# Cross attention of a decoder layer: 32 rows per head instead of masked queries, two transposed products per slot

### Which function is being tuned?

```
def _L0_xattn_ref(x, c, Wq, bq, Wk, bk, Wv, bv, Wo, bo):   # N_HEADS 8, CHANNELS 64, K_CH 8
    q = split_heads(_proj(x, Wq, bq))      # (b, 8, 256, 8)
    k = split_heads(_proj(c, Wk, bk))
    v = split_heads(_proj(c, Wv, bv))
    q = _apply_rotary(q_emb, q)
    k = _apply_rotary(k_emb, k)
    scores = jnp.einsum('bhtc,bhsc->bhts', q, k) / math.sqrt(K_CH)
    p_attn = jax.nn.softmax(scores, axis=-1)
    out = jnp.einsum('bhts,bhsc->bhtc', p_attn, v)
    out = out.transpose(0, 1, 3, 2).reshape(b, N_HEADS * K_CH, t_t)
    return _proj(out, Wo, bo)
x = _layernorm(x + _L0_attn_ref(x, ...), axis=-1)
x = _layernorm(x + _L0_xattn_ref(x, ctx_2048, ...), axis=-1)
x = _layernorm(x + _L0_ffn_ref(x, ...), axis=-1)
```

### What was edited?

Each head gets 32 rows of its own in `dense`: 24 rows of high and low parts and a row 25, in which the queries have the negated maxima and the keys have ones. The four rows of four heads stand at partitions 0, 32, 64 and 96. The rows get there through DRAM: six DMAs write the parts into `planes`, and one DMA per b reads them back; the rows of the weight matrices are reordered for this. The head masks and `qbd` go, with `blocks`, and `rope` and `high_parts` of VectorE. A slot has two score products of 24 rows on strip hh and two transposed ones of 25 rows on strip (hh + 2) % 4, for the block before (a whole block behind instead of half a block). The weighted sum is made in every fourth slot, with both halves in one go. Maxima come out negated, and are turned for all eight heads at once. The rotary products move from VectorE to GpSimd, as do the high parts and the output; ScalarE copies the plain projection; biases go in as a table. Values are loaded again into `vin`, and values are added to their bias in one instruction. The pipeline of cross attention runs from 3 blocks ahead to 3 behind (2 and 2 before). Constants are loaded by more DMAs during self attention.

```diff
...
+        late += [(t[16 * i:16 * i + 16, :], d[n][0:8, :].unsqueeze(1).to_broadcast([8, 2, T])) for i in range(8)]
...
+    late += [(planes[k, i, :, 3, :, :].rearrange("h x t -> h (x t)"), spare[i:i + 1, :].to_broadcast([8, 16 * T]))
+             for k in range(2) for i in range(2)]
...
+            def shift_rows(t, b):
+                sp.wait_ge(s_mTc, 2 * t.n + b + 1)
+                sp.sem_inc(s_past_sp, 1)
+                sp.dma_start(dense[24:P:32, t.k, b, 0, :, :].rearrange("p g (c t) -> p (g c) t", c=2),
+                             shiftT[:, b, :]).then_inc(s_shift[b][t.k], 16)
+            def write_planes(t):
+                sp.wait_ge(s_lo, t.n + 1)
+                sp.sem_inc(s_past_sp, 1)
+                if t.since(2):
+                    for b in range(2):
+                        m, v = landed(s_dense[b], t.at(-2))
+                        sp.wait_ge(m, v)
+                        sp.sem_inc(s_past_sp, 1)
+                for r, of in enumerate([(0, 2), (1, 2), (1, 3)]):
+                    for i in range(2):
+                        sp.dma_start(planes[t.k, i, :, r, :, :], parts[:, of[i], :]).then_inc(s_planes[t.k], 16)
+            def dense_rows(t, b):
+                m, v = landed(s_planes, t, 6)
+                sp.wait_ge(m, v)
+                sp.sem_inc(s_past_sp, 1)
+                if t.since(2):
+                    sp.wait_ge(s_ST, 16 * (t.n - 2) + 8 * b + 8)
+                sp.sem_inc(s_past_sp, 1)
+                sp.dma_start(dense[:, t.k, b, :, :, :].rearrange("p i g t -> p i (g t)"),
+                             planes[t.k, :, 4 * b:4 * b + 4, :, :, :].rearrange("i h r (d g) t -> (h r d) i (g t)", g=2)
+                             ).then_inc(s_dense[b][t.k], 16)
...
-            def scores(t, b, h):
+            pe.wait_ge(W["s_turned"], 4)
+            def scores_and_turned(t, u, b, h):
                 g, hh = h // 4, h % 4
-                if h == 0:
-                    pe.wait_ge(s_bd, 2 * t.n + b + 1)
-                c = 16 * t.n + 8 * b + h
-                if t.since(1) or b > 0 or h >= 2:
-                    pe.wait_ge(s_max, c - 1)
-                for tt in range(2):
-                    mm = pe.matmul(psS[h % 2][:, tt, :], qbd[0:96, t.k, b, g, hh, tt * P:tt * P + P],
-                                   dense[0:96, t.k, b, g, 1, :], start=True, stop=True)
-                mm.then_inc(s_S, 1)
-            def shift_turn(t, b, g):
-                pe.wait_ge(s_sh, 4 * t.n + 2 * b + g + 1)
-                if t.since(1) or b > 0 or g > 0:
-                    pe.wait_ge(s_mTc, 4 * t.n + 2 * b + g)
+                turned = (hh + 2) % 4
+                q, j = slice(32 * hh, 32 * hh + 24), slice(32 * turned, 32 * turned + 25)
+                if t is not None:
+                    for half in range(2):
+                        c = 16 * t.n + 8 * b + h
+                        if half == 0:
+                            if h == 0:
+                                m, v = landed(s_dense[b], t)
+                                pe.wait_ge(m, v)
+                            if t.since(1) or b > 0 or h >= 2:
+                                pe.wait_ge(s_max, c - 1)
+                        mm = pe.matmul(psS[h % 2][:, half, :], dense[q, t.k, b, 0, g, half * P:half * P + P],
+                                       dense[q, t.k, b, 1, g, :], start=True, stop=True)
+                        if half == 1:
+                            mm.then_inc(s_S, 1)
+                if u is not None:
+                    for half in range(2):
+                        c = 16 * u.n + 8 * b + h
+                        if half == 0:
+                            if h == 0:
+                                m, v = landed(s_shift[b], u)
+                                pe.wait_ge(m, v)
+                            if u.since(1) or b > 0 or h >= 2:
+                                pe.wait_ge(s_exp, c - 1)
+                        mm = pe.matmul(psT[h % 2][:, half, :], dense[j, u.k, b, 1, g, half * P:half * P + P],
+                                       dense[j, u.k, b, 0, g, :], start=True, stop=True)
+                        if half == 1:
+                            mm.then_inc(s_ST, 1)
+            def shift_turn(t, b):
+                pe.wait_ge(s_max, 16 * t.n + 8 * b + 8)
+                if b == 0:
+                    if t.since(1):
+                        pe.wait_ge(s_mTc, 2 * t.n)
+                    else:
+                        pe.wait_ge(s_vaug, t.n + 1)
+                elif t.at(1).there():
+                    pe.wait_ge(s_vaug, t.n + 2)
+                else:
+                    pe.wait_ge(s_mTc, 2 * t.n + 1)
+                pe.transpose(psN16[0:16, 0:P], negmax[:, b, :], W["ident16"][:, :]).then_inc(s_mT, 1)
+            def weighted(t, b, g):
+                n = 4 * t.n + 2 * b + g
+                pe.wait_ge(s_exp, 4 * n + 4)
                 if b == 0 and g == 0:
-                    if t.at(2).there():
-                        pe.wait_ge(s_swp, t.n + 3)
-                if b == 1 and g == 0 and t.at(1).there():
-                    pe.wait_ge(s_vaug, t.n + 2)
-                pe.transpose(psN16[0:8, 0:P], shift[:, b, g, :, :].rearrange("p h c -> p (h c)"),
-                             W["ident16"][:, :]).then_inc(s_mT, 1)
-            def scores_t(t, b, c):
-                g, st, pr = c // 4, c // 2 % 2, c % 2
-                if not t.since(1) and b == 0 and c == 0:
-                    pe.wait_ge(s_ones, 1)
-                if c % 4 == 0:
-                    m, v = nth(s_shift[b][g], t)
-                    pe.wait_ge(m, v)
-                n = 16 * t.n + 8 * b + c
-                if t.since(1) or b > 0 or c >= 2:
-                    pe.wait_ge(s_exp, n - 1)
-                pe.matmul(psT[c % 2][:, :, :].rearrange("p a t -> p (a t)"), dense[0:97, t.k, b, g, 1, st * P:st * P + P],
-                          qbd[0:97, t.k, b, g, 2 * pr:2 * pr + 2, :].rearrange("p a t -> p (a t)"),
-                          start=True, stop=True).then_inc(s_ST, 1)
-            def weighted(t, b, q):
-                g, st = q // 2, q % 2
-                u = 8 * t.n + 4 * b + q
-                pe.wait_ge(s_exp, 2 * u + 2)
-                if q == 0:
                     pe.wait_ge(s_vaug, t.n + 1)
-                if st == 0 and (t.since(1) or b > 0):
-                    pe.wait_ge(s_U, 4 * t.n + 2 * b + g - 1)
-                for hh in range(4):
-                    mm = pe.matmul(psO[g][32 * hh:32 * hh + 32, 0:T], vaug[:, t.k, b, st, 4 * g + hh, :],
...
-                                   prob[:, q, hh // 2, hh % 2, :], start=(st == 0), stop=(st == 1),
-                                   skip_group_check=True, tile_position=(0, 32 * hh))
+                if t.since(1) or b > 0:
+                    pe.wait_ge(s_U, n - 1)
+                for st in range(2):
+                    for hh in range(4):
+                        mm = pe.matmul(psO[g][32 * hh:32 * hh + 32, 0:T], vaug[:, t.k, 16 * st + 8 * b + 4 * g + hh, :],
+                                       prob[:, g, hh, st, :], start=(st == 0), stop=(st == 1), skip_group_check=True,
+                                       tile_position=(0, 32 * hh))
                 mm.then_inc(s_PV, 1)
...
+                pv, pv2 = it.at(-1), it.at(-2)
                 for n in range(16):
-                    half, c = divmod(n, 8)
-                    if it.there():
-                        scores(it, half, c)
-                    t, b = (it, 0) if half else (pv, 1)
-                    if t.there():
-                        scores_t(t, b, c)
-                    t, b, q = (t, b, c // 2 - 1) if c >= 2 else (pv, half, 3)
-                    if t.there() and c % 2:
-                        weighted(t, b, q)
-                    if n == PE_AT["maxima11"] and pv.there():
-                        shift_turn(pv, 1, 1)
-                    if n == PE_AT["sums0"] and pv.there():
+                    scores_and_turned(it if it.there() else None, pv if pv.there() else None, n // 8, n % 8)
+                    if n == 0 and it.at(2).there():
+                        project_swapped(it.at(2))
+                    if n == 1 and pv2.there():
+                        weighted(pv2, 1, 1)
+                    if n == 2 and it.at(2).there():
+                        project_qk(it.at(2))
+                    if n == 3 and it.there():
+                        project_v(it)
+                    if n == 4 and pv.there():
+                        shift_turn(pv, 1)
+                    if n == 5 and pv.there():
+                        weighted(pv, 0, 0)
+                    if n == 6 and pv2.there():
+                        unorm_turn(pv2, 1)
+                    if n == 8 and pv2.there():
+                        out_turn(pv2)
+                    if n == 9 and pv.there():
+                        weighted(pv, 0, 1)
+                    if n == 10 and pv2.there():
+                        project_o(pv2)
+                    if n == 11 and it.there():
```

(179 more changed lines are left out.)

242 lines of the change are left out of this document (83 added, 159 removed).

### What does the profiler show before the change?

One profiled execution on the slowest core, in us unless ns is written; L12 is line 12 of the kernel. 1 busy time (PEld: TensorE's weight loads), 2 busy tenths in 40 slices (PEclk: granted clock), 3 DMA queues, 4 the chain that ended last, 5 costly groups with the idle time before them and its releaser, 6 DMA issues. The chain is left out here.

```text
span 1191.9 us, 28654 instructions
## 1 busy us (share of the span) xinstructions
PE 1064.8 (89%) x8018; PEld 594.3 (50%) x8018; DVE 935.3 (78%) x2146; ACT 640.5 (54%) x1405; POOL 663.8 (56%) x1223
## 2 busy tenths in 40 slices
PE   2988888874998999999999999999979999999984
PEld 1455444443444545544544544544435566566653
DVE  4888888973777877878878878878848889889882
ACT  1677777751666766766767767766741122212211
POOL 2777777746665676676666666666201342432342
PEclk9999999986999999999999999999989999999998
DMA  2111111211223121111121121111130011011101
GB/s 71 40 58 53 53 53 53 62 55 38 82 74 93 52 55 49 51 56 48 52 56 47 52 56 48 51 53 43 33 98 18 18 36 54 18 54 54 36 18 35
DMA packets 78916, 60.27 MB, mean 51 GB/s; under 512 B 14736, under 2 KB 77584, under 8 KB 78864
## 3 DMA queue, kind: packets, MB, share of 16 engines
q1 hardware_dynamic: 78864, 59.63, 17.2%
HBM read 34.15 MB, written 12.58 MB: 39 GB/s over the span
## 5 line engine op out<-in xcount | busy, mean ns | idle before, releaser
L1155 DVE TENSOR_REDUCE b_rowmax<-b_psS 128x2 f32<-128x512 f32 x512 | 340.4, 685 | 117.1 <-PE b_psS L915 115.0
L1087 ACT ACTIVATE b_prob<-b_psT 128x512 f32<-128x512 f32 x512 | 298.6, 598 | 93.2 <-PE b_psT L947 91.2
L1286 POOL TENSOR_SCALAR b_qbd<-b_dense,w_headmask 96x256 f16<-96x256 f16 x512 | 239.8, 487 | 107.6 <-DMA b_dense<-b_parts 107.6
L915 PE MATMUL b_psS<-b_dense,b_qbd 96*128 96x256 f16 x1024 | 200.3, 277 | 12.4 <-POOL b_qbd L1286 10.7
L947 PE MATMUL b_psT<-b_qbd,b_dense 97*128 97x512 f16 x512 | 195.4, 382 | 1.1 <-DMA b_qbd<-b_shiftT 1.1
L1641 POOL TENSOR_TENSOR c_h<-c_h,c_key 128x512 f32<-128x512 f32 x64 | 79.2, 1270 | 201.2 <-DVE c_key L1590 201.2
L961 PE MATMUL b_psO<-b_prob,b_vaug 128*32 128x256 f32 x2048 | 163.6, 391 | 0.2 <-ACT b_prob L1087 0.2
L1515 ACT ACTIVATE c_th<-c_psG 128x512 f32<-128x512 f32 x64 | 38.2, 597 | 206.4 <-PE c_psG L1458 206.4
L915 PEld LDWEIGHTS b_psS<-b_dense,b_qbd 96*128 96x128 f16 x1024 | 79.5, 98 | 106.2 <-issue 65.2
L1469 PE MATMUL c_psD<-w_wd,c_h 128*128 128x256 f32 x512 | 116.5, 387 | 9.0 <-POOL c_h L1641 9.0
L733 POOL TENSOR_SCALAR a_kbd<-a_qkT,a_headmask 128x256 f32<-128x256 f32 x256 | 116.9, 478 | 0.0
(11 more groups left out here) (144 smaller groups left out, 1808.8 us busy)
## 6 DMA issues: line engine op xcount, KB each, us to landing
b_dense<-b_parts SPq DMA_DIRECT2D x384, 32.0 KB, 1.9
a_xin<-in_x_dram SPq DMA_DIRECT2D x32, 128.0 KB, 2.1
a_xres<-in_x_dram SPq DMA_DIRECT2D x32, 128.0 KB, 2.0
x_dram<-w_a_xout SPq DMA_DIRECT2D x32, 128.0 KB, 1.9
w_b_xin<-x_dram SPq DMA_DIRECT2D x32, 128.0 KB, 2.1
w_b_cin<-in_ctx_dram SPq DMA_DIRECT2D x32, 128.0 KB, 2.1
b_xres<-x_dram SPq DMA_DIRECT2D x32, 128.0 KB, 2.0
x_dram<-w_b_xout SPq DMA_DIRECT2D x32, 128.0 KB, 1.9
```

The lines of the kernel that those rows point to most:

```text
L915: mm = pe.matmul(psS[h % 2][:, tt, :], qbd[0:96, t.k, b, g, hh, tt * P:tt * P + P], dense[0:96, t.k, b, g, 1, :], start=True, stop=True)
L1087: act.activation(prob[:, c // 2, c % 2, :, :], psT[c % 2][:, :, :], ACT.Exp, scale=SCALE_B).then_inc(s_exp, 1)
L1155: nc.vector.tensor_reduce(rowmax[:, b, h // 4, h % 4, :], psS[h % 2][:, :, :], AX.X, ALU.max).then_inc(s_max, 1)
L1286: ins = nc.gpsimd.tensor_scalar(qbd[0:96, t.k, b, g, hh, :], dense[0:96, t.k, b, g, 0, :], W["headmask"][0:96, hh:hh + 1], 1.0, ALU.mult, ...
```

### How long did it take before?

| | |
|---|---|
| median of three runs | 1192.21 us |
| profiled execution: span | 1191.9 us |
| TensorE matmul busy | 1064.8 us (89%) |
| VectorE busy | 935.3 us (78%) |
| ScalarE busy | 640.5 us (54%) |
| GpSimd busy | 663.8 us (56%) |
| DMA, mean over the span | 51 GB/s |

### What was predicted before the run?

TensorE's queue was taken to bound cross attention, a block falling from about 18 to 15.5 us: 32 x 2.5 = 80 us gained, 8 us lost at the ends, 1192 - 80 + 8 = 1120 us, range 1075 to 1160.

### Did it help?

Slower: a run takes 5.3% more time than it did.

The changed kernel takes 1258.34 us, median of four runs (1247.49 to 1261.01), against 1192.26 us (1191.51 to 1193.70): 1.053 of the time before, 95% interval 1.049 to 1.057. It is slower by 66 us; the forecast was 1120 us.

The account below looks back on a forecast made before the run.

Parts of the forecast that it names:

- The clock was held to stay as it was: Cross attention: durations read with TensorE at full granted clock and summed for the changed kernel, without a clock term.
- Strips of rows run side by side: Cross attention slots: row strips assumed to overlap as column strips do, a slot falling from 0.44 to about 0.25 us.
- 0.15 us for each such step, 1.3 us per block: TensorE in cross attention: estimated cost of nine other steps per block leaving and re-entering the row strips.
- 15.5 us per block: Cross attention: block time after the change, set by TensorE's queue, from about 18 us; 32 x 2.5 = 80 us gained.
- a block of 18 us: Cross attention before: sixteen slots, eight sums, some 4.6 us of other steps and gaps, set by TensorE's queue.
- VectorE would starve in the crowded slots: Cross attention's first slots: scores stay at most two slots ahead, so VectorE starves; block time taken as 15.5 us.
- 3.0 us less: TensorE per block of cross attention: saving from slots falling to about 0.25 us as row strips overlap.
- 8 us lost at the ends: Pipeline one block longer; first block goes through four GpSimd passes and through memory and back: 8 us lost.
- about 274 us: Start of cross attention in the kernel before, said to run to 870 us.
- The strongest way to a slower kernel: Row strips don't overlap, switches cost 1.3 us per block against 0.8 saved, ends add 8: 1216 us; slower overall 0.06.

### Why was the prediction wrong?

The main cause of the slowdown is TensorE's clock. The changed products use 24 or 25 of 128 rows, and in cross attention the granted clock fell from 1.00 to 0.83 to 0.88, in stretches at half (1.2 GHz) between stretches at full (2.4 GHz). With useless 128-row products put into TensorE's waits, and nothing else changed, the clock was 1.00 from 400 us to the last blocks and the kernel took 1196.1 us instead of 1258.3: 62 of the 66 us lost are the clock. Of the 138 us between forecast and measurement, the clock is thus 62, a block that is 1.8 us longer than forecast even at full clock 58, and the ends most of the rest.

- **The clock was held to stay as it was.** The forecast read all durations at full clock and summed them, without a term for the clock. That is the main step that failed. Fewer rows at work and more waits both bore on it: filling the waits with 128-row products, or shortening two of the waits by doing VectorE's values and division one slot earlier (1154.9 us, clock 1.00), each brought it back, and 24-row products in the waits did so by about half (1229.4 us). With all four products on one 24-row strip, so that they run one after the other, the kernel took 1615.8 us at clock 0.50 in cross attention, with TensorE 95% busy; with the same products on 128 rows 1193.3 us at clock 1.00, with TensorE 92% busy. The Trainium skill (TensorE: Matmul & The Clock Gate, Part 1) says that the clock follows how busy the engine has been of late; here the busier of two kernels had the lower clock, so busy time as a profile shows it doesn't tell it. Work at half clock takes longer, which itself raises the busy share: the changed kernel shows 95% in a stretch at half clock and 87% at full. How rows and time are weighed stays open.
- **Strips of rows run side by side: right.** The forecast took it that strips of rows overlap as strips of columns did. Four products of a slot take 0.23 us at full clock; it had 0.25, from 0.44 before. The Trainium skill (TensorEngine Tiling (Array Packing), Key Properties) says that tiles work independently and that a change of tiling mode drains the engine; the trace agrees with the first (starts 0.01 us apart), and for the second, a turn of the unnormalised sums that held the queue 0.43 us after 128-row products holds it 0.59 us between strips, with 0.1 us more ahead of it. The forecast had 0.15 us for each such step, 1.3 us per block; the timelines give some 1.8 us.
- **15.5 us per block: wrong by 1.8 us, even at full clock.** A block took 17.3 us there, because the forecast had no term for the waits of TensorE, the second step that failed. What the steps hold its queue was below my sum, not above it (which began from a block of 18 us that had a wait of 0.8 us for VectorE in it): the timeline gives 13 slots of 0.33 us, 3 of 0.24, four sums of 1.00, two projections of 1.05, one of 0.64, turns of 0.59 twice, 0.37 once and 0.15 twice, and the output at 0.63, together some 14.2 us. The other 3 us are waits. I had written that VectorE would starve in the crowded slots, but had not priced that TensorE then waits for VectorE in program order: 1.1 to 1.4 us for the values ahead of the turn of the maxima, and up to 0.8 us for the division ahead of the output turn. With those two steps of VectorE one slot earlier a block took 15.96 us at full clock. With the maxima taken over half of the keys it took 16.5 us, so VectorE's time per slot is a smaller part of it.
- **What the overlap of strips was worth: hardly anything as placed.** With 128-row products that can't overlap the steps hold the queue some 15.9 us against 14.2, but a block took 17.65 us against 17.3, where I had counted 3.0 us less 1.3 us of changes between strips and the whole array.
- **8 us lost at the ends: too little.** GpSimd's first scale for a norm of cross attention starts at 349.8 us instead of 327.6, 22 us later. 7.2 us of it come ahead of cross attention: its first projections start at 277.9 us instead of 270.7 (not at about 274 us, as said of the kernel before), and VectorE waited 5.9 us in self attention for loads of x, 0.8 us before; these loads stand in the same queue as the added loads of constants. First scores start at 296.6 us instead of 287.7. The rest, another 13 us, I put down to the deeper pipeline, at a clock of 0.61 between 300 and 330 us where it was 0.97; no run tests that. With the clock held up by the useless products the norms from first to last took 523.8 us instead of 546.7 us, 22.9 us less, and the first came 23.8 us later: that is why the kernel ends where it ended before. The added loads were not put back alone, so their share is read from the trace only.
- **The strongest way to a slower kernel was the wrong one.** I named strips that don't overlap, 1216 us. They did overlap, and the clock took the time.

### What carries over to other kernels?

Where TensorE is the limit, a change that makes its products use fewer rows needs a term for the clock: ask how much of the array works at a time and how long the engine stands idle, and look at the granted clock of the stretch before anything else. And a queue that got shorter doesn't shorten the loop if the engine then waits in program order for a step that another engine has behind a slot's work: here moving two such steps by one slot was worth 103 us, and turned a slowdown of 5% into a gain of 3%.

### What did the hardware show beyond that?

- Useless work made the kernel faster: three float32 products of 256 columns per block, 1.3 us of TensorE's time, took 62 us off. On 24 rows they took 29 us off.
- At half clock the time is lost in the whole pipeline: with all products on one strip, blocks took 31.35 us, and VectorE's busy share fell to 41%.
- The clock stayed at half for 982 us on end in that run, with TensorE 95% busy: a full queue alone did not bring it back. With two strips at work at once and TensorE as busy, it was back after some 17 us each time.
